# Eighteen expert steps from six batches' rows, and the row stores of the last two batches beside them

### What is the reference?

```python
# x: (8, 1024, 512) f32; 8 experts, hidden width 256, two experts per row
x = x + layernorm(attention(layernorm(x)))     # scores y y^T, softmax over axis=1, context
z = layernorm(x)
gates = softmax(z @ gate_w);  topk_g, topk_i = top_k(gates, 2)
tok_w = topk_g.sum(-1);       sel = rows' two chosen experts
h = gelu(z @ w1[e] + b1[e], exact);  y = h @ w2[e] + b2[e]
x = x + layernorm(sum over chosen e of y * tok_w)
```

### Which lines change?

- The first 18 lower steps (GA) take full tiles of 256 rows of batches 0 to 5 only. Their table (`early_table`) is made in the last batch's scores. The other 20 lower steps and the 38 upper steps have tables of their own, made by VectorE beside steps 6 to 11. The number of steps stays at 76.
- No rows are stored in the last batch. Batch 6's sixteen stores go beside steps 1 to 8, batch 7's beside steps 9 to 16, two a step. Columns of step 18 are fetched only when all of them have landed.
- The end of the last batch (normalisation, logits, router) moves into steps 0 to 5 on PE, ACT and DVE.
- All sixteen weight blocks are loaded and split in the last batch, first all w1 and then all w2; the two loads that stood behind it move into it. The buffers are laid out so that the first two steps' columns can be fetched while the last contexts run. The bias table b2 is loaded after the last weight block.

```diff
     N = 2 * G
+
+    GA = -(-(S * (B - 2) - (E - 1) * (SLOT - 1)) // SLOT)
+    GB = G - GA
...
-            for s in range(8):
+        def expert_steps(eng, one, ready):
+
+            for s in range(GA):
                 one(s, s, 0)
-            with eng.Fori(0, (G - 8) // 6) as i:
+            ready(2)
+            for s in range(GA, GA + 2):
+                one(s, s, 0)
+            with eng.Fori(0, (G - GA - 2) // 6) as i:
                 for c in range(6):
-                    one(6 * i + 8 + c, 8 + c, 0)
+                    one(6 * i + GA + 2 + c, GA + 2 + c, 0)
...
+                if last:
+
+                    sp.wait_ge(pv_done, T * b)
+                    for i in range(4):
+                        load_weights(i)
...
+                    if last and 4 + 2 * t < STAGES:
+                        for i in range(4 + 2 * t, 6 + 2 * t):
+                            load_weights(i)
...
+                            for u in range(T):
+                                sp.wait_ge(scat[k][u], 32 * (B // 2 - 1))
+                        sp.wait_ge(tab_done, 1)
+                        sp.wait_ge(plo_done, NT)
+                        for g in range(2):
+                            load_cols(g, g)
+                            load_meta(g, g)
+                    if not (last and t >= T - 2):
+                        sp.wait_ge(x1_done, m + 1)
+                        sp.dma_start(xres[:, t % 2, :], xt_v[bass.ds(m + 2, 1)].rearrange("n p d -> p (n d)")
+                                     ).then_inc(xres_in[t % 2], 16)
+                    if isinstance(b, int) and b < 2 and (t == 0 or t >= 5):
+                        write_pads(next(pads, None))
...
+            sp.wait_ge(pv_done, NT)
+            for g in range(2, GA):
                 load_cols(g, g)
                 load_meta(g, g)
-            with sp.Fori(0, (G - 8) // 6) as i:
+                if g in (3, 4):
+                    turn_z(B - 1, 1, T - 5 + g)
+
+            for par in range(2):
+                for t in range(T):
+                    sp.wait_ge(scat[par][t], 32 * B // 2)
+            sp.wait_ge(tab_done, 2)
+            for g in range(GA, GA + 2):
+                load_cols(g, g)
+                load_meta(g, g)
+            with sp.Fori(0, (G - GA - 2) // 6) as i:
                 for c in range(6):
-                    load_cols(6 * i + 8 + c, 8 + c)
-                    load_meta(6 * i + 8 + c, 8 + c)
...
 
 
             SEND = {3: (0,), 4: (1,), 5: (2,), 6: (3,)}
-            SEND_LAST = {2: (0,), 3: (1, 2), 4: (3,), 5: (4, 5), 6: (6, 7)}
 
...
                         power(rstd_z[:, t:t + 1], var_z[:, t:t + 1], z_var, m + 1, z_rstd)
-                    if not is_first(b):
-                        for u in (SEND_LAST if is_last(b) else SEND).get(t, ()):
-                            if not (is_last(b) and u == T - 1):
-                                scatter(b - 1, 1 - par, u)
+                    if not is_first(b) and not is_last(b):
+                        for u in SEND.get(t, ()):
+                            scatter(b - 1, 1 - par, u)
...
-            for t in range(T):
-                scatter(B - 1 if t < CUT else B, 1, t)
-
...
+            REST = range(1, 9)
+            LAST = range(9, 17)
+
             def step(s, c, hi):
                 if hi == 0 and (not isinstance(s, int) or s >= 1) or c == G:
                     send_lower(s - 1, c - 1)
+                if c in REST:
+                    scatter(B - 2, 0, c - REST[0])
+                if c in LAST:
+                    scatter(B - 1, 1, c - LAST[0])
                 if hi == 1 and c >= G + 1 and (not isinstance(s, int) or s <= N):
                     power_u(s - 1, c - 1)
                 if hi == 1 and c >= G + 2:
...
-            expert_steps(pool, step)
+            expert_steps(pool, step, lambda k: None)
...
                     hidden_high(s, c % 2)
+
+                if c < 2:
+                    norm_z(B - 1, T - 2 + c)
+                    z_high(B - 1, B // 2 - 1, 1, T - 2 + c)
+                if c == 2:
+                    copy_logits(B - 1)
+                if c == 3:
+                    router_exp(B - 1)
                 if c == G + 1:
...
+            def early_table(part):
+
+                if part == 0:
+                    dve.wait_ge(tab_step, 1)
+                    dve.wait_ge(consts, NCONST)
+                    dve.wait_ge(route, ROUTE * (B - 2))
+                    dve.tensor_tensor(lens[:, :], carry[0:1, 0:E], list_at[:, 0:E], ALU.subtract).then_inc(tab_step, 1)
+                    dve.wait_ge(tab_step, 2)
...
+                    dve.tensor_reduce(tab_r[:, 0:GA], early_row[:, :, :], X, ALU.add).then_inc(tab_step, 1)
+                    dve.tensor_copy(tile_e[:, 0:GA], tab_e[:, 0:GA])
+                    dve.wait_ge(tab_step, 10)
+                    dve.scalar_tensor_tensor(tab_r[:, 0:GA], tab_g[:, 0:GA], float(SLOT), tab_r[:, 0:GA], ALU.mult, ALU.add).then_inc(tab_step, 1)
+
+                    dve.tensor_tensor(v_step[:, 0:E], v_end[:, 0:E], v_tiles[:, 0:E], ALU.subtract).then_inc(tab_step, 1)
...
+                    dve.tensor_scalar(tile_row[:, 0:GA], tab_r[:, 0:GA], float(SLOT), None, ALU.add).then_inc(tab_done, 1)
...
+            def table(ph, part):
+
+                base = EARLY + TAB * ph
+                n, at = (G, G) if ph else (GB, GA)
+                ends = carry[0:1, ph * E:(ph + 1) * E]
...
                     if t >= 2:
                         z_offset(b, t - 2)
                     if not is_first(b):
-                        for part in ({1: (0,), 2: (2,), 3: (3,)} if is_last(b) else {1: (0,), 3: (2,), 4: (3,)}).get(t, ()):
+                        for part in ({1: (2,), 2: (3,)} if is_last(b) else {1: (0,), 3: (2,), 4: (3,)}).get(t, ()):
                             router(b - 1, 1 - par, part)
                     if is_last(b):
                         for i in split_under(t):
                             weights_low(i)
-                        if t == T - 1:
-                            router(b, par, 0, B - 1, 0, CUT)
...
+            def last_batch(c):
+
+                if c == 0:
+                    z_step(NT - 1, T - 1)
+                    z_low(B - 1, 1, T - 2)
+                    z_offset(B - 1, T - 1)
+                if c == 1:
+                    z_low(B - 1, 1, T - 1)
+                if c == 2:
+                    router(B - 1, 1, 0)
+                if c == 3:
+                    router(B - 1, 1, 1)
+                if c == 4:
+                    router(B - 1, 1, 2)
+                if c == 5:
+                    router(B - 1, 1, 3)
+                if 6 <= c < 9:
+                    table(0, c - 6)
+                if 9 <= c < 12:
+                    table(1, c - 9)
+
             def step(s, c, hi):
...
                 context(b, par, 1, [6, 7])
+                if is_last(b):
+                    ranks(b - 1)
                 for t in range(2, T):
...
-                    if t == (2 if is_last(b) else 3) and not is_first(b):
+                    if t == 3 and not is_first(b) and not is_last(b):
                         ranks(b - 1)
 
...
+            pe.wait_ge(tab_done, 1)
             pe.wait_ge(exp_done, NT)
-            logits(B - 1, T - 4)
-            logits(B - 1, T - 3)
-            ranks(B - 1, 0, CUT)
-            logits(B - 1, T - 2)
-            logits(B - 1, T - 1)
-            ranks(B, CUT, T)
-
-            pe.wait_ge(tab_done, 1)
-            pe.wait_ge(rank_done, B + 1)
-            pe.wait_ge(slot_done, B + 1)
 
...
+
+                if c < 2:
+                    logits(B - 1, T - 4 + c)
+                if c == 2:
+                    logits(B - 1, T - 2)
+                    logits(B - 1, T - 1)
+                if c == 4:
+                    ranks(B - 1)
+
+            def ready(k):
+                if k == 3:
+                    pe.wait_ge(slot_done, B)
+                pe.wait_ge(tab_done, k)
             pe.wait_ge(wlo_done, STAGES)
-            expert_steps(pe, step)
...
```

More of the change, by code:

```diff
@@ L51, in attention_then_experts @@
     assert T == 8 and KD == 4 and S == 2 * HALF and D == HALF and MH == 2 and B % 2 == 0 and B >= 6
-    assert G == 38
+    assert G == 38 and GA == 18
     x_v = x.rearrange("b (t p) d -> b p t d", p=P)
@@ L136, in attention_then_experts @@
         v_next = sb("v_next", [1, V], F32)
+        v_from = sb("v_from", [1, E], F32)
+        list_at = sb("list_at", [1, LISTS], F32)
+        pads_f = sb("pads_f", [1, G], F32)
+        early = sb("early", [1, GA, E], F32)
+        early_row = sb("early_row", [1, GA, E], F32)
         tab_g = sb("tab_g", [1, G], F32)
@@ L191, in attention_then_experts @@
             yo = sb("yo", [P, 2, 2, ROW], F32, a)
-            zin = sb("zin", [P, 6, 2, ROW - D], F32, a)
+            sT += [sb(f"sT{i}", [P, SH, 2 * KD, P], F16, a) for i in range(2, 6)]
+            passed = sb("passed", [1, G, V], F32, a)
+            passed_row = sb("passed_row", [1, G, V], F32, a)
```

(184 more changed lines are left out.)

191 lines of the change are left out of this document (77 added, 114 removed).

### Where does the old version spend its time?

One profiled execution on the slowest core, in us unless ns is written; L12 is line 12 of the kernel. 1 busy time (PEld: TensorE's weight loads), 2 busy tenths in 40 slices (PEclk: granted clock), 3 DMA queues, 4 the chain that ended last, 5 costly groups with the idle time before them and its releaser, 6 DMA issues.

```text
span 1149.7 us, 24368 instructions
## 1 busy us (share of the span) xinstructions
PE 1012.3 (88%) x6896; PEld 599.9 (52%) x6897; DVE 757.9 (66%) x2089; ACT 620.6 (54%) x1063; POOL 535.5 (47%) x541
## 2 busy tenths in 40 slices
PE   2999999999899999999984059999999899999993
PEld 1545545445354454554531036666666666666662
DVE  5566767867767678676586843333343788778885
ACT  4866748568376494774753322232323565666663
POOL 2052165464644745546448723333333455544554
PEclk9999999999999999999997579999999899999998
DMA  8588698585974957748569859998899899999991
GB/s 243 218 168 189 225 197 235 114 179 178 182 181 118 200 179 156 140 130 183 137 206 274 276 121 207 188 206 202 208 200 189 209 243 245 249 230 237 232 244 40
DMA packets 371814, 223.00 MB, mean 194 GB/s; under 512 B 316176, under 2 KB 320272, under 8 KB 371600
## 3 DMA queue, kind: packets, MB, share of 16 engines
q1 hardware_dynamic: 349328, 150.31, 60.7%
q0 software_dynamic: 22400, 71.62, 19.0%
HBM read 64.61 MB, written 86.48 MB: 131 GB/s over the span
## 4 chain that ended last, share of the span: by engine, by line
PE 29%; DVE 26%; issue 16%; POOL 15%; ACT 5%; SPq 4%; DMA 3%; ACTq 1%; DVEq 1%; POOLq 0%
POOL slot_lists L522 8%; PE h_ps L1348 8%; PE y_ps L1364 7%; PE c_ps L1260 7%; PE s_ps L1240 5%; DVE u L1162 4%; DVE yl L1154 3%; DVE yo L1192 3%; POOL x L548 3%; SPq L435 2%; ACT junk L759 2%; POOL rstd_c L515 2%; DVE y L866 2%; PE s_ps L1246 1%; DMA sT<-slot_lists 1%
## 5 line engine op out<-in xcount | busy, mean ns | idle before, releaser
L1260 PE MATMUL c_ps<-y,p_hi 128*128 128x512 f16 x1024 | 306.8, 381 | 17.3 <-ACT ctxn L617 17.3
L1348 PE MATMUL h_ps<-sT,w_hi 128*128 128x256 f16 x1216 | 206.8, 275 | 31.7 <-DMA sT<-slot_lists 28.0
L1240 PE MATMUL s_ps<-yT 128*128 128x512 f16 (+3 forms) x1152 | 202.1, 327 | 26.3 <-DMA yT<-y 20.4
L1260 PE MATMUL c_ps<-y,p_lo 128*128 128x512 f16 x512 | 195.0, 381 | 0.0
L522 POOL DMA_INDIRECT slot_lists<-z,slot x128 | 147.4, 1152 | 43.8 <-issue 33.1
L1348 PE MATMUL h_ps<-sT,w_lo 128*128 128x256 f16 x608 | 167.3, 275 | 0.0
L1260 PEld LDWEIGHTS c_ps<-y,p_hi 128*128 128x128 f16 x1024 | 96.7, 98 | 132.1 <-ACT ctxn L617 26.9
L1240 PEld LDWEIGHTS s_ps<-yT 128*128 128x128 f16 x1152 | 102.3, 98 | 102.6 <-issue 24.0
L744 ACT ACTIVATE h<-h_ps,b_col 128x256 f32<-128x256 f32 x152 | 63.4, 469 | 164.8 <-PE h_ps L1348 164.8
L1348 PEld LDWEIGHTS h_ps<-sT,w_hi 128*128 x1216 | 117.9, 99 | 56.4 <-issue 35.4
L617 ACT ACTIVATE ctxn<-c_ps,off_c,rstd_c 128x512 f32<-128x512 f32 x64 | 49.6, 776 | 170.9 <-DVE off_c L810 170.9
(11 more groups left out here) (161 smaller groups left out, 1669.8 us busy)
## 6 DMA issues: line engine op xcount, KB each, us to landing
yl<-lower_sum SPq DMA_DIRECT2D x38, 520.0 KB, 4.1
xres<-in_L_attn_x SPq DMA_DIRECT2D x64, 256.0 KB, 2.9
y<-in_L_attn_x SPq DMA_DIRECT2D x7, 2048.0 KB, 9.2
stage<-in_L_ffn_w SPq DMA_DIRECT2D x16, 512.0 KB, 5.5
slot_lists<-pad SPq DMA_DIRECT2D x15, 520.0 KB, 4.2
lower_sum<-pad SPq DMA_DIRECT2D x8, 520.0 KB, 7.3
sT<-slot_lists SPq DMA_TRANSPOSE x152
y<-in_L_attn_x SPq DMA_DIRECT2D x4, 512.0 KB, 5.5
```

The costliest lines, as they stand in the source:

```text
L1240: last = pe.matmul(row[:, lo:hi], yT[:, l, mine], yT[:, r, lo:hi], start=(k == 0 and i == 0), stop=(k == KD - 1 and i == 2))
L1260: last = pe.matmul(c_ps[t % 3][:, :], l[:, j, rows], y16[:, par, j, r:r + D], start=(j == 0 and i == 0), stop=(j == T - 1 and i == 2))
L1348: last = pe.matmul(into, l, sT[:, c % 6, :, kk, :], start=(k == 0 and i == 0), stop=(k == KD - 1 and i == 2))
```

### How fast was the old version?

| | |
|---|---|
| time, median of 3 runs | 1151.76 us (1150.63 to 1154.29) |
| profiled execution, its own time | 1151.43 us |
| its span | 1149.7 us |
| PE busy | 1012.3 us (88%) |
| VectorE (DVE) busy | 757.9 us (66%) |
| ScalarE (ACT) busy | 620.6 us (54%) |
| GpSimd (POOL) busy | 535.5 us (47%) |
| HBM read, written | 64.61 MB, 86.48 MB |

### What did the forecast say?

Between attention and steps, a chain of stores, router and table was taken as the bound, not TensorE; 1151.8 - 53 - 3 + 14 + 6 + 6 = about 1122 us, range 1104 to 1140.

### Did it help?

The kernel now needs 1.3% more time.

The changed kernel takes 1171.26 us, the median of four runs (1159.35 to 1182.25), against 1152.7 us of the kernel before beside it: a ratio of 1.0133, with a 95% interval of 1.0096 to 1.0171. It is slower, where a gain of 30 us was forecast. The execution in the first profile took 1182.25 us and counts as slow, so the ratio, which is of fast runs alone, leaves it out and is not the quotient of the two medians.

A forecast was written before the change was run, and what follows sets the result against it.

The forecast's parts named there:

- The hole goes almost whole, 53 us: Between attention and the steps, PE stands empty about 53 of 61.4 us; the change takes nearly all of it off the path.
- 3 more in the contexts: Last contexts: without GpSimd's stores, 3 of the 5.0 us for which PE waited for ctxn go too.
- The tail in the first steps costs 6 us: First steps: they wait for the tail's chain between the engines and for b2, about 6 us, an estimate.
- The stores crowd the DMA engines in steps 1 to 16 and cost 14 us: Steps 1 to 16: 32 row stores bring about 25 us of DMA, 21 us if all showed; 14 taken.
- Waiting for the last stores ahead of step 18 costs 6 us: Step 18: its fetch waits until the last stores land, draining six steps of fetching ahead; about 6 us, an estimate.
- The strongest way to a slower kernel: Steps 1 to 16: stores and column transposes hold each other up, 9 us a step, 59 more; 1167 us; slower at 0.05.
- forecast net gain: Whole kernel: from 1151.8 to about 1122 us, a gain of 30 us; faster by over 0.3% at 0.93.

### Why was the forecast wrong?

The main cause of the measured outcome: the 32 row stores beside steps 1 to 16, with the wait for the last of them ahead of step 18, cost some 30 us, and the shorter hole between attention and steps gained only 29. With these stores left out the kernel took 1135.7 us in one execution, some 17 less than the kernel before beside it (1152.5) and 35 less than the changed kernel's 1170.3 in a second set of runs (its lists end with batch 5, but from step 17 on it is no shorter than the kernel before: 104.0 us to step 37 against 104.3, and 269.2 from there to the end against 268.1); with the same stores at one a step instead of two it took 1156.0. The end of the last batch's work, now in the first steps, cost another 15 us.

Point by point, in the changed kernel's profile of 1168.7 us against the profile before; a stretch of steps runs from a step's first store into `lower_sum` on GpSimd to that of another:

1. *The hole goes almost whole, 53 us, and 3 more in the contexts.* This step of the forecast failed most. Step 0's first product moved from 674.5 to 642.9 us, 31.6 instead of 56. Two causes were on SyncE's and VectorE's lists and were not in the sum. First, four weight loads were put ahead of the last two z tiles' transposes of batch 6 in SyncE's order, and PE waited for them in the last scores:

```profile
PE z_ps L1362 <- DMA zT<-z: 9.3, 1, 9.3
```

   With the transposes issued first (and the first two weight splits one to two score blocks later) this wait was gone, step 0 started 11.1 us earlier and the kernel took 1159.4 us. The Trainium skill, page "DMA: Bandwidth & Descriptors", section "Queues, rings and completion order", says that each DMA engine takes a queue's descriptors in the order of its ring. The trace agrees: PE waits for transposes that stand behind 2 MB of weights, and the wait goes when they stand ahead of them. Second, VectorE splits two weight blocks in each of the last context tiles. Its last two pairs, in the same profile:

```profile
628.72 3.42 DVE L932 SCALAR_TENSOR_TENSOR w_lo<-stage,w_hi 128x1024 f16<-128x1024 f32 x2
...
635.62 3.42 DVE L932 SCALAR_TENSOR_TENSOR w_lo<-stage,w_hi 128x1024 f16<-128x1024 f32 x2
```

   The pairs come 6.9 us apart, and a context tile on PE takes 5.2 (24 products at 0.215 us from start to start), so VectorE sets the pace of the last tiles. SyncE issues step 0's columns behind the transposes of these tiles, at 636.7, and PE, done with the contexts at 627.6, waits for them until 642.9. The last split ends at 639.0, and by the program the steps wait for it too, so moving the columns alone could gain no more than 4 us. It gained nothing: with these columns two tiles earlier and the last logits two steps later, on top of one store a step, the kernel took 1151.0 us and step 0 started at 643.3, since the last two weight loads now stood behind the columns and the last split ended at 642.2. How far step 0 would move with a quicker split was not tried. PE's waits for `ctxn` in the last contexts fell from 5.0 to 3.2 us, so of the 3 us counted there 2 came.

2. *The tail in the first steps costs 6 us.* It cost 14.9 from step 0 to step 4 (21.1 to 36.0). PE's own order held logits in steps 1 and 2 whose columns were not there, and it stood 5.2 and 4.8 us for them:

```profile
PE s_ps L1362 <- DMA zT<-z: 10.0, 2, 5.2
```

   The other 5 us are busy time of PE, 20.7 us before and 26.0 here with the logits in it, at a granted clock of 0.86 instead of 1.00:

```profile
657.00:693.00 36.00, 25.99 (x197) 17.78 (x195) 14.24 (x49) 8.97 (x16) 16.11 (x16) 0.86 0.93 206
```

   With these logits two steps later, in the run just named, that stretch fell by 7 us (35.9 to 28.8), but the next one, to step 16, grew by 5 (62.4 to 67.2).

3. *The stores crowd the DMA engines in steps 1 to 16 and cost 14 us.* The mechanism was right and the term too small: 19.5 us here (steps 4 to 16: 65.1 to 84.6), 30.8 in the execution of 1182 us. It shows in SyncE's issues of a step's two transposes of columns, which last longer. Before the change (start, duration):

```profile
703.32 2.63 SPq L435 DMA_TRANSPOSE sT<-slot_lists  x2
...
708.18 2.75 SPq L435 DMA_TRANSPOSE sT<-slot_lists  x2
...
713.26 2.64 SPq L435 DMA_TRANSPOSE sT<-slot_lists  x2
```

   and in the changed kernel:

```profile
718.37 5.84 SPq L382 DMA_TRANSPOSE sT<-slot_lists  x2
...
726.25 8.15 SPq L382 DMA_TRANSPOSE sT<-slot_lists  x2
...
736.31 12.26 SPq L382 DMA_TRANSPOSE sT<-slot_lists  x2
```

   PE waited 27.4 us for columns from 690 to 800 us, 8.6 of them at step 18 (point 4). The page "DMA: Bandwidth & Descriptors" of the Trainium skill says in "Issuing engines are not separate DMA queues" that transfers of all issuing engines run on the same 16 DMA engines and interleave; the trace agrees, as beside GpSimd's stores a pair of SyncE's transposes takes up to 12.3 us, against 2.6 to 3.9 before. The forecast gave every store the same price. The runs do not: two stores a step for sixteen steps cost 19.5 us, one a step for as long nothing that shows (62.4 us for steps 4 to 16 against 65.1 before), and two a step beside steps 9 to 16 alone, with batch 6's put back into the last contexts, nothing either (63.0; that kernel took 1155.7 us). What makes sixteen steps of it so much worse than eight was not shown.

4. *Waiting for the last stores ahead of step 18 costs 6 us.* It cost 10.9 (16 to 17: 5.0 to 15.9 us). SyncE waited for the stores, PE then for the columns:

```profile
SPq L478 <- DMA slot_lists<-z,slot: 10.6, 3, 5.4
```

```profile
784.50 0.60 PE L1430 MATMUL h_ps<-sT,w_hi 128*128 128x256 f16 x2 [8.59 <-DMA sT<-slot_lists]
```

   With one store a step this wait stays (17.3 us from step 16 to 17), and without the stores it is gone (5.3 us). The wait was foreseen; its price was an estimate, and too low.

5. *The strongest way to a slower kernel.* It was named: stores and transposes holding each other up until the sixteen steps take 9 us each, 1167 us. The mechanism showed, but the time (1170) came out near it by luck, as the sum is another: steps 4 to 16 took 7.1 us each, and the rest is points 1, 2 and 4.

Of the 47 us between the forecast net gain (30) and the measured loss (17 between the spans), 24.4 are point 1, 11.4 point 2 with the start of step 0 (17.4 instead of 6), 5.5 point 3 and 4.9 point 4; less than 1 us lies behind step 17.

### What carries over to other kernels?

When work is moved off a gap, write down what each engine's program order holds just before the gap ends: here four loads ahead of two transposes and weight splits on VectorE helped to keep nearly half of the gap alive. Beside a stage whose DMA engines were at a share of 0.95, two stores a step were free for eight steps and cost 19.5 us for sixteen, and one a step was free for sixteen; so move transfers in at the lowest rate that their reader allows. And a barrier on the last such transfer empties the fetching ahead, so its price here was 11 us, two steps and not a short gap.

### What did the runs show of the hardware that was not expected?

The crowded stretch is not a limit of bytes: with two row stores a step the DMA engines moved 216 GB/s at a share of 1.12, with one a step 231 GB/s at 1.01, and in steps 17 to 37 of that kernel 239 GB/s at 1.03 with PE busy 104.96 of 106.00 us. The highest share thus went with the lowest rate of these three, and a share above 1 alone does not mean that PE waits. Why the transposes lose so much beside a steady pair of stores is open. The granted clock was lower where PE had waited: 1.00 in steps 4 to 16 with one store a step, 0.92 with two, and 0.68 between steps 16 and 17, where PE was busy 9.1 of 16.0 us:

```profile
777.60:793.60 16.00, 9.10 (x53) 6.18 (x54) 2.07 (x4) 1.47 (x3) 2.01 (x3) 0.68 0.66 134
```
